# Opening the edge sums with a two-column product, and adding the experts' results by scatters onto the output

**Trace summary.** One profiled execution on the slowest core, in us unless ns is written; L12 is line 12 of the kernel. 1 busy time (PEld: TensorE's weight loads), 2 busy tenths in 40 slices (PEclk: granted clock), 3 DMA queues, 4 the chain that ended last, 5 costly groups with the idle time before them and its releaser, 6 DMA issues.

```text
span 1340.6 us, 18878 instructions
## 1 busy us (share of the span) xinstructions
PE 1134.3 (85%) x5370; PEld 843.8 (63%) x5371; DVE 486.0 (36%) x1731; ACT 351.7 (26%) x669; POOL 159.2 (12%) x176
## 2 busy tenths in 40 slices
PE   3666656639999999999999999999999639999970
PEld 0333333317565565656587888888888629999970
DVE  7898898831010101010103222312130444444434
ACT  0777777730111111111110000001000014444430
POOL 2101100100000000000004020211202022222220
PEclk9887887769999999999999999999999859999995
DMA  7233433466232423522376342434421562222218
GB/s 211 98 147 147 196 159 134 196 264 220 93 118 91 145 79 118 181 80 95 136 285 224 103 165 79 150 130 138 149 89 62 194 190 71 71 71 71 71 51 283
DMA packets 77294, 186.07 MB, mean 139 GB/s; under 512 B 11934, under 2 KB 50791, under 8 KB 75585
## 3 DMA queue, kind: packets, MB, share of 16 engines
q1 hardware_dynamic: 69842, 166.16, 35.3%
q0 software_dynamic: 6960, 19.31, 4.2%
q10 hardware_dynamic: 447, 0.00, 0.0%
HBM read 120.80 MB, written 64.64 MB: 138 GB/s over the span
## 4 chain that ended last, share of the span: by engine, by line
PE 76%; DVE 9%; issue 5%; DMA 4%; ACT 3%; SPq 1%; DVEq 1%; POOL 1%; POOLq 0%; ACTq 0%
PE psum L688 33%; PE psum L825 7%; PE psum L836 7%; PE psum L717 6%; PE psum L707 6%; PE psum L670 5%; DVE pick_m L957 5%; PE psum L754 3%; PE psum L699 3%; PE psum L691 1%; ACT strip L541 1%; DMA ring<-a_d 1%; ACT psum L518 1%; SPq L415 1%; DVEq L957 1%
## 5 line engine op out<-in xcount | busy, mean ns | idle before, releaser
L688 PE MATMUL psum<-ring,gp 128*128 128x512 f32 (+1 forms) x1400 | 324.1, 382 | 2.4 <-DVE diag_lo L983 1.9
L688 PEld LDWEIGHTS psum<-ring,gp 128*128 128x128 f32 x1400 | 247.1, 188 | 49.6 <-issue 2.8
L670 PE MATMUL psum<-pick_m,pick_s 128*128 128x400 f16 x616 | 159.4, 416 | 95.8 <-DVE pick_m L957 47.6
L670 PEld LDWEIGHTS psum<-pick_m,pick_s 128*128 128x128 f16 x616 | 84.5, 138 | 170.1 <-issue 159.6
L688 PE MATMUL psum<-ring,xp 128*128 128x512 f32 (+1 forms) x700 | 174.4, 397 | 18.4 <-DVE diag_lo L983 18.4
L957 DVE TENSOR_SCALAR pick_m<-col_h,key 128x400 f16<-128x400 f16 x616 | 159.5, 330 | 0.0
L688 PEld LDWEIGHTS psum<-ring,xp 128*128 128x128 f32 x700 | 125.7, 190 | 52.6 <-issue 29.7
L825 PEld LDWEIGHTS psum<-xbT,w_now 128*128 128x128 f32 x864 | 106.4, 194 | 4.9 <-ACT xbT L607 2.2
L825 PE MATMUL psum<-xbT,w_now 128*128 128x128 f32 x864 | 107.1, 278 | 1.5 <-DVE w_now L1148 1.0
L980 DVE SCALAR_TENSOR_TENSOR diag_f<-ident,scale,ring 128x128 f32<-128x128 f32 x50 | 25.3, 506 | 222.8 <-DMA ring<-a_d 221.7
L836 PE MATMUL psum<-we,hbT 128*128 x432 | 102.1, 380 | 0.0
(11 more groups left out here) (176 smaller groups left out, 859.9 us busy)
## 6 DMA issues: line engine op xcount, KB each, us to landing
ring<-a_d SPq DMA_DIRECT2D x60, 1280.0 KB, 5.6
a_d<-strip SPq DMA_DIRECT2D x12, 3200.0 KB, 9.0
we<-in_L_ffn_W_dram SPq DMA_DIRECT2D x2, 4096.0 KB, 21.0
xb<-rows_d SPq DMA_DIRECT2D x54, 129.0 KB, 2.1
g_d<-g_st POOLq DMA_DIRECT2D x11, 512.0 KB, 3.2
ys<-y_d SPq DMA_DIRECT2D x8, 640.0 KB, 8.9
ring<-a_d SPq DMA_DIRECT2D x10, 320.0 KB, 3.3
xp_f<-in_x_dram SPq DMA_DIRECT2D x1, 3072.0 KB
```

The source lines that it names most:

```text
L670: pe.matmul(psum[:, ds(off, MC)], pick_s[:, h, :, k], pick_m[:, h, k, :], start=False, stop=False, skip_group_check=True).then_inc(items_d ...
L688: mm = pe.matmul(to[:, 0:w], of, moving, start=(s == 0 and k == 0), stop=last and not mine)
```

**Timings so far.**

| what | before |
|---|---|
| time, median of 3 | 1344.29 us |
| the profiled execution's own time | 1342.33 us |
| its span, first to last instruction | 1340.6 us |
| busy: TensorE / weight loads / VectorE / ScalarE | 1134.3 / 843.8 / 486.0 / 351.7 us |
| mean granted TensorE clock | 0.927 of full speed |
| expert products in the chain of waits | up to 1298.2 us, then no more TensorE work |

**Task.**

```python
def _gin_agg(h, src, dst, eps, n_nodes):
    agg = jax.ops.segment_sum(h[src], dst, num_segments=n_nodes)
    return (1.0 + eps) * h + agg
...
h = _gin_agg(x, src, dst, eps1, n)
h = relu(h @ W1a + b1a); h = relu(h @ W1b + b1b)      # 256 -> 512 -> 512
h = _gin_agg(h, src, dst, eps2, n)
h = relu(h @ W2a + b2a); out = h @ W2b + b2b          # 512 -> 512 -> 256
...
gate_scores = x @ Wg + bg                             # 8 experts
_, idx = jax.lax.top_k(gate_scores, 2)
h = gelu(einsum('td,edh->teh', x, W1) + b1); y = einsum('ted', h, W2) + b2   # 256 -> 512 -> 256
out = (y * mask_of_the_two).sum(experts)
...
x = x + gnn(layernorm(x), edge_index, ...)
x = x + ffn(layernorm(x), ...)
```

**Modification.** In the edge matrix, ScalarE's clears go. Before each item's product TensorE runs a product of two columns with a zero operand and `start=True` into the two PSUM columns behind the 400 of the bank of the *next* target group (one more such product precedes the first item), and the item's own product then adds with `start=False`. ScalarE empties one bank per copy (200 copies of 128 x 400) in place of two. The table that TensorE's sequencer reads has 16 words a group in place of 8, and the wait before a group is on the copies of the emptied banks.

In the last part, the residual goes from `xs` to `out` block by block during the second graph layer (the last two blocks ahead of the load of the experts' weights, on the same queue), and each expert block is added to `out` by an indirect DMA with addition; padding rows fall outside the bounds and are dropped. A block's scatter waits until the scatter of two blocks earlier has landed, and for the one just before it where the expert changes. `y_d`, its read-back, the two additions and the final store are gone; the destination is the node's index alone, so the list's rows are one word shorter, and two additions to `dest` are gone.

```diff
@@ sync engine
+            def put_residual(b):
+                sp.wait_ge(x2_made, b + 1)
+                t0, n = b * BW, len(tiles_of(b))
+                if n == BW:
+                    sp.dma_start(out[t0 * P:(t0 + n) * P, :].rearrange("(t p) d -> p t d", p=P), xs[:, t0:t0 + n, :]).then_inc(out_put, 16)
+                else:
+                    sp.dma_start(out[t0 * P:N, :], xs[0:TAIL, t0, :]).then_inc(out_put, 16)
...
                         load_group(L, b, q)
+                        if L == 1 and 1 <= b < BLKS - 1 and q == QG - 1:
+                            put_residual(b - 1)
...
             sp.wait_ge(ring_used, 2 * BLKS * QG)
+            for b in range(BLKS - 2, BLKS):
+                put_residual(b)
             sp.dma_start(we1[:, :, :, :].rearrange("p e k n -> p (e k) n"),
...
-            for u in range(UB):
-                sp.wait_ge(block_put[u], middle * 16 + 32)
-            for g, (t0, t1, n) in enumerate(parts_out):
-                for k in range(2):
-                    r0 = k * NP + t0 * P
-                    sp.dma_start(ys[0:n, k, t0:t1, :],
-                                 y_d[r0:r0 + (t1 - t0 - 1) * P + n, :].rearrange("(t p) d -> p t d", p=n)).then_inc(ys_in[g], 16)
-            for g, (t0, t1, n) in enumerate(parts_out):
-                sp.wait_ge(summed, g + 1)
-                sp.dma_start(out[t0 * P:(t1 - 1) * P + n, :].rearrange("(t p) d -> p t d", p=n),
-                             xs[0:n, t0:t1, :]).then_inc(out_put, 16)
@@ GpSimd
-            with pool.Fori(0, middle + 2) as n:
+            pool.wait_ge(out_put, 16 * BLKS)
+            def add_rows(u):
+                pool.nop(nofuse=True)
+                pool.indirect_dma_start(out[:, :], bass.IndirectOffsetOnAxis(dest_i[:, u:u + 1], 0), yb[:, u, :], None,
+                                        bounds_check=N - 1, oob_is_err=False,
+                                        compute_op=ALU.add).then_inc(block_put[u], 16)
+            def other_expert(i, u):
+                landed = pool.value_load(put_upto[0:1, ds(i, 1)], min_val=16, max_val=16 * BTURNS)
+                pool.wait_ge(block_put[(u - 1) % UB], landed)
...
+            with pool.Fori(1, middle + 2) as n:
                 for u in range(UB):
                     pool.wait_ge(by_out, n * UB + (u + 1))
-                    pool.indirect_dma_start(y_d[:, :], bass.IndirectOffsetOnAxis(dest_i[:, u:u + 1], 0),
-                                            yb[:, u, :], None).then_inc(block_put[u], 16)
+                    pool.wait_ge(block_put[(u - 2) % UB], n * 16 + (16 if u == 2 else 0))
+                    other_expert(n * UB + u, u)
+                    add_rows(u)
@@ ScalarE
-            for p in range(NB // 2):
-                clear(p)
+            act.nop(nofuse=True).then_inc(evac, NB)
...
-                act.copy(strip[:, s % 2, :, c * DT:(c + 2) * DT].rearrange("p s (t d) -> p t s d", t=2),
-                         pair(p).rearrange("p t (s d) -> p t s d", d=DT)).then_inc(evac, 1)
-                if p + NB // 2 < ATILES // 2:
-                    act.wait_ge(evac, p + 1)
-                    clear(p)
+                act.copy(strip[:, s % 2, :, c * DT:(c + 1) * DT],
+                         bank[t % NB][:, 0:MC].rearrange("p (s d) -> p s d", d=DT)).then_inc(evac, 1)
@@ TensorE
+            def clear(at_bank, h, k):
+                pe.matmul(psum[:, at_bank], pick_s[:, h, :, k], zero_h[:, :], start=True, stop=True, skip_group_check=True)
+            clear(slice(MC, MC + 2), 0, 0)
             with pe.Fori(0, IGROUPS // 2) as n:
                 for h in range(2):
-                    for k in range(0, IG + 1, 4):
+                    for k in range(0, 2 * NB, 4):
                         pe.load(reg[k:k + 4], table[0:1, ds(n * 2 + h, 1), k:k + 4].rearrange("p g k -> p (g k)"))
                     pe.reg_alu(turn, reg[IG], 1, ALU.max)
-                    pe.wait_ge(bank_free, pe.snap(turn, min_val=1, max_val=ATILES // 2))
+                    pe.wait_ge(evac, pe.snap(turn, min_val=1, max_val=ATILES + 1))
                     pe.wait_ge(onehots, n * 2 + (h + 1))
                     for k in range(IG):
                         off = pe.snap(reg[k], min_val=0, max_val=(NB - 1) * 512)
+                        after_ = pe.snap(reg[NB + k], min_val=MC, max_val=(NB - 1) * 512 + MC)
+                        clear(ds(after_, 2), h, k)
                         pe.matmul(psum[:, ds(off, MC)], pick_s[:, h, :, k], pick_m[:, h, k, :], start=False, stop=False,
                                   skip_group_check=True).then_inc(items_done, 1)
```

More of the change, by code:

```diff
@@ L60, in gnn_moe_kernel @@
     BTURNS_MIN = -(-2 * N // (P * UB))
-    RW = D + 2
-    GT = 5
+    RW = D + 1
     assert H == 512 and D == 256 and E == 8 and TAIL > 0 and CTAIL > 0 and CFULL == CHUNKS - 1
@@ L85, in gnn_moe_kernel @@
         rows_d = nc.dram_tensor("rows_d", [(E * RB + 1) * P, RW], F32).ap()
-        y_d = nc.dram_tensor("y_d", [2 * NP + BLOCKS * P, D], F32).ap()
         w2b = sb("w2b", [P, KH, D])
@@ L118, in gnn_moe_kernel @@
         block_expert_i = sb("block_expert_i", [P, BLOCKS], I32)
-        dest = sb("dest", [P, 3, BLOCKS])
+        dest = sb("dest", [P, BLOCKS])
         dest_i = sb("dest_i", [P, UB], I32)
+        put_before = sb("put_before", [P, BTURNS, UB])
+        put_upto = sb("put_upto", [P, BLOCKS], I32)
         XPO = DIRECT * 2 * H * 4
@@ L149, in gnn_moe_kernel @@
         ones_h = at(o, "ones_h", [P, 2], F16)
-        zero = at(o + 32, "zero", [P, 1])
+        zero_h = at(o + 32, "zero_h", [P, 2], F16)
         o += 64
@@ L157, in gnn_moe_kernel @@
         o += IPAD * 2 + 16
+        table = at(o, "table", [P, IGROUPS, 2 * NB], I32)
+        o += IGROUPS * 2 * NB * 4 + 32
         assert IPAD * 4 % 32 == 0 and o <= XPO
@@ L172, in gnn_moe_kernel @@
         o = X2 + 20480
[L173 to L176, removed]
+        ends = at(o, "ends", [P, ATILES], I32)
+        o += ATILES * 4
         assert o <= X2 + TILES * D * 4
@@ L180, in gnn_moe_kernel @@
         row_ends = at(RING + IPAD * 4, "row_ends", [P, ATILES])
+        next_i = at(RING + IPAD * 8, "next_i", [P, IPAD], I32)
         assert RING + 2 * TILES * SW * 4 <= X2 - 18432
@@ L232, in gnn_moe_kernel @@
         assert o <= RING
-        ys = at(RING, "ys", [P, 2, TILES, D])
-        assert RING + 2 * TILES * D * 4 <= Z3 + 20544
         psum = ctx.enter_context(nc.psum_tensor("psum", [P, 8 * 512], F32))
@@ L243, in gnn_moe_kernel @@
             S("spans_made"), S("cols_made"), S("cols_read"), S("counted"), S("tables_made"))
-        onehots, items_done, bank_free, evac = S("onehots"), S("items_done"), S("bank_free"), S("evac")
+        onehots, items_done, evac = S("onehots"), S("items_done"), S("evac")
         strip_put = [S(f"strip_put{s}") for s in range(STRIPS)]
@@ L265, in gnn_moe_kernel @@
         block_put = [S(f"block_put{u}") for u in range(UB)]
-        ys_in = [S(f"ys_in{g}") for g in range(len(range(0, FULL, GT)) + 1)]
-        first_added, summed, out_put = S("first_added"), S("summed"), S("out_put")
+        out_put = S("out_put")
         dve, act_s, pool_s = S("dve"), S("act_s"), S("pool_s")
-        parts_out = [(t0, min(t0 + GT, FULL), P) for t0 in range(0, FULL, GT)] + [(FULL, TILES, TAIL)]
         CP = [P] * (CB - 1) + [CLAST]
@@ L339, in _ @@
                     sp.dma_start(to, of).then_inc(weights_in, 16)
-            sp.wait_ge(consts, 18)
+            sp.wait_ge(consts, 19)
             sp.dma_start(rows_d[E * RB * P:(E * RB + 1) * P, :], fill[:, :]).then_inc(fill_put, 16)
@@ L356, in _ @@
             for s in range(STRIPS):
-                sp.wait_ge(evac, min((s + 1) * (SW // DT), ATILES) // 2)
+                sp.wait_ge(evac, NB + min((s + 1) * (SW // DT), ATILES))
                 w = SW if s < STRIPS - 1 else SLAST
@@ L408, in _ @@
                     load_block(m, UB + u)
-            for u in range(UB):
-                sp.wait_ge(block_put[u], middle * 16 + 32)
-            for g, (t0, t1, n) in enumerate(parts_out):
-                for k in range(2):
-                    r0 = k * NP + t0 * P
-                    sp.dma_start(ys[0:n, k, t0:t1, :],
-                                 y_d[r0:r0 + (t1 - t0 - 1) * P + n, :].rearrange("(t p) d -> p t d", p=n)).then_inc(ys_in[g], 16)
-            for g, (t0, t1, n) in enumerate(parts_out):
-                sp.wait_ge(summed, g + 1)
-                sp.dma_start(out[t0 * P:(t1 - 1) * P + n, :].rearrange("(t p) d -> p t d", p=n),
-                             xs[0:n, t0:t1, :]).then_inc(out_put, 16)
-            sp.wait_ge(out_put, 16 * len(parts_out))
         @block.gpsimd
@@ L432, in _ @@
             pool.memset(ones_h[:, :], 1.0).then_inc(consts, 1)
-            pool.memset(zero[:, :], 0.0).then_inc(consts, 1)
+            pool.memset(zero_h[:, :], 0.0).then_inc(consts, 1)
             pool.iota(item_neg[:, :], [[-512, IPAD]], base=0, channel_multiplier=0, **f32).then_inc(consts, 1)
@@ L444, in _ @@
```

(88 more changed lines are left out.)

**Outcome.** The edit cost 10.5% of the run time.

The kernel takes 1485.91 us after the change (four runs, 1484.12 to 1487.04) against 1344.17 us before in the same comparison. The ratio is 1.1055 (95% interval 1.1036 to 1.1074): 10.6% slower. The forecast was 1294 us.

What follows compares the result with a forecast made beforehand. It took VectorE, and TensorE part of the time, to bound the item stage, and TensorE the expert loop at 3.7 us a block. The sum was 1344 - 33 - 23 + 6 = 1294 us, range 1263 to 1325.

Steps and rivals of the forecast that it cites:

- The item stage: Building the edge matrix, before the graph layers: clears go and evictions halve, a gain of 22 to 24 us.
- the 238 us: Item stage: forecast length after the change, 2.7 us for each of 88 groups, in place of 262 us.
- That ScalarE's clears were in the way: Item stage: the chain passes through an eviction of 0.83 us and a clear of 0.84; ScalarE would leave it.
- a floor of 211 us: Item stage: with ScalarE out of the chain, VectorE at about 2.4 us a group would allow 211 us.
- The price of the openings in the array: Item stage, TensorE: seven products with openings take 3.4 to 3.6 us at the low clock, 2 to 2.2 at full.
- That TensorE would be busy and hold a higher clock: Item stage: TensorE would be the limit part of the time, but busy then, and should hold a higher clock.
- The tail: End of the kernel: about 35.7 us of read-back, additions and store go; less the slower scatter, a gain of 33 us.
- the slower scatter: End of the kernel: an adding scatter takes up to twice the 2.40 us of a plain one to land.
- The one way to a slower kernel: Expert loop: adding scatters over 12 us, 54 blocks lose over 120 us, kernel near 1415 us; slower had chance 0.06.
- The later load of the experts' weights: Before the experts: the load waits for the last residual, 7 us after the last graph product; costs about 6 us.

Runs made afterwards that it cites:

- the expert part alone: The kernel before with only the early store of the residual and the adding scatters onto the output, item stage as before: 1321.75 us against 1344.52, ratio 0.9829.

**Why the prediction was wrong.**

**The main cause** is the time of TensorE's sequencer in the item stage. To know the bank that is to be opened, the change gives it two more register loads a group (+1.04 us) and a second address step an item (+0.92 us over seven items); 0.11 us of waiting for one-hots goes. That makes 4.58 us a group in place of 2.75, and over 88 groups 161 us, the growth that the stage shows (241.8 to 403.0 us). Two more register loads alone, put into the kernel before with nothing else, took 1427.3 us against 1345.0, the stage 325.9 us against 241.8. Taken from the changed kernel in turn, two of the four loads shortened the stage by 97.3 us (403.0 to 305.7), the second address step by 58.9 (to 246.8), and the opening products themselves by 5.4 (to 241.4). The whole kernel then took 1323.1 us, about the time of the expert part alone (1321.75 us).

**The item stage, forecast 23 us shorter, became 161 us longer: this step failed.** The forecast counted 2.7 us for each of 88 groups from the duration of the products, a second weight load and the clock, and had no term for the sequencer; a group took 4.58 us. The diff showed both costs: the loop over table words goes to 16 in place of 8, and each item has a second address taken from a register. The trace of before had the price of the first, 176 loads of 332 ns each, started 0.49 us apart with their address steps. Two more of them are 88 x 0.98 = 86 us, and that alone would have turned the forecast's sign. The base was wrong too: the 238 us were set against a stage of 262 us, which held 19 us behind the last item that the change does not touch. Against the 241.8 us of the items they would have been a gain of 4 us and not of 23.

**That ScalarE's clears were in the way, and that VectorE would set a floor of 211 us once they went: wrong.** The chain of waits passed again and again through an eviction of 0.83 us and a clear of 0.84, but with the clears gone, the evictions single, two register loads and no openings, the stage took 241.4 us against 241.8. VectorE's floor (2.4 us a group) was never reached, as the sequencer's steps add up to 2.75 us. A wait of TensorE is put down to the engine that ended last, and ScalarE had often just ended while the sequencer was still at its loads. The "issue" of 0.3 to 0.9 us behind each such clear was the sign: at 187.67 us of the trace of before, where the products really had waited for VectorE's one-hots, they started 0.13 us after the last of them. The rows of the trace of before, a clear first and then the one-hots:

```profile
157.38 0.84 ACT psum L518
158.22 0.94 issue
...
187.21 0.33 DVE pick_m L957
187.54 0.13 issue
187.67 0.56 PE psum L670 x2
```

**The price of the openings in the array was taken too high, and it hardly mattered.** The forecast had 0.85 to 1.05 us a group at the low clock (3.4 to 3.6 in place of 2.55). With the opening put into the item's own bank, so that it needs no address of its own, the step from item to item is 0.37 us in place of 0.33 at that clock, and 0.22 in place of 0.18 at the full one, so 0.3 us a group; and that kernel takes only 6.7 us more than one without openings, 0.08 us a group.

**That TensorE would be busy and hold a higher clock: wrong, though not shown to cost anything.** All 616 products of 400 columns took 497 to 542 ns after the change; before, 332 ns was the least and 541 the most. With the opening in the item's own bank, where the trace has the clock of the stage, such products took about 360 ns at the full clock and about 500 at half. So after the change these are the durations of the 1.2 GHz level throughout:

```profile
L691 PE MATMUL psum<-pick_m,pick_s x616: 497/501/542, 41.9 to 444.9; 128*128 128x400 f16 x154
```

```profile
L670 PE MATMUL psum<-pick_m,pick_s x616: 332/333/541, 38.5 to 280.3; 128*128 128x400 f16 x154
```

At that level seven pairs take 7 x 0.37 = 2.6 us of a group of 4.58; the array was not what the groups waited for. That no faster clock would have shortened the stage is argued from this and from the sequencer's records, not tried.

**The tail, forecast 33 us shorter, became 29.5 us shorter: right, a little too large.** The read-back of the results, the additions and the store are gone, 35.7 us. An adding scatter takes 3.55 to 3.8 us from issue to landing where a plain one took 2.4, and GpSimd 1.55 us to write it where it took 0.96. The last rows of the chain of waits after:

```profile
1468.73 3.55 DMA out_dram<-yb,dest_i
...
1474.43 1.55 POOL out_dram L490
```

The forecast gave the slower scatter 2.4 us, and it cost 1.2: from the start of the last product to its scatter's landing it is 6.5 us in place of 5.3. What the forecast left out is the end of the program. Once the last scatter has landed (1477.15 us), GpSimd's closing instruction runs for 4.56 us, and the span ends 5.0 us after the landing. Before, that instruction took 5.70 us, but beside the read-back, where it cost nothing:

```profile
L67 POOLq DRAIN  x1: 4562/4562/4562, 1477.4 to 1477.4; - x1
```

```profile
L68 POOLq DRAIN  x1: 5698/5698/5698, 1302.4 to 1302.4; - x1
```

GpSimd waited 92.9 us in all for the landing of earlier scatters, but the expert blocks kept TensorE's pace of 3.7 us, since two may be in flight. The one way to a slower kernel that the forecast described, adding scatters of over 12 us, did not come; the chance of 0.06 that it gave to "slower" had no place for the cause that made it so.

**The later load of the experts' weights, forecast to cost 6 us, cost 7.3: right in size, by a path that the forecast did not name.** The store of the last residual is issued at 1224.28 us, 6.2 us after the last graph product (the forecast had 7), and the two loads of weights (the second is L392) and that of a bias (L394) stand behind it on the same queue. What the experts then waited for was not the weights but the stores that fill the list's padding rows: they are issued behind the bias load, and landed at 1262.7 us:

```profile
1224.28 0.26 SPq L366
...
1225.00 5.75 SPq L392
1230.80 16.74 SPq L394
...
1256.62 6.05 DMA rows_d<-fill
```

Before, the first weight load was issued 0.1 us after the last graph product, the bias load held the queue for 14.8 us in place of 16.7, and the scatters of the nodes' rows landed last, at 1091.0 us.

With these two terms alone the forecast would have been 1317 us; the kernel with the expert part of the change alone took 1321.75 us.

**What to carry to other kernels.**

Where a loop takes addresses from registers, count the sequencer's own instructions a turn (register loads, address steps, branch) and add up their start-to-start times from the trace before the engines' busy time is looked at; if the sum is the period, the sequencer is the limit, however the waits are labelled. A wait that is put down to an engine which ended long before the waiting product starts, with "issue" in between, is a sign of that. Extra products that reuse an address already in hand were nearly free there (5 us for 616 of them), while one more address per item was not (59 us, and 84 to 97 us for the register loads).

A variant that computes wrong sums can do other work behind them. Here one run had 57 expert blocks in place of 54, 11 us; comparing the stage and the counts of its instructions, and not only the whole time, shows it.

**What the runs showed of the hardware that was not expected.**

A register load has two durations. In the kernel before, 125 of 176 loads took about 0.33 us and 51 more, 0.88 us on average; in the kernel after, 61 of 352 were long. At the start of 48 of those 51, and of 55 of those 61, DMA packets were moving, 14 to 15 at a time on average, and at the start of only 4 and 7 of the short ones that were made in the item stage. These are the stores of the strips of the edge matrix. The store issued at 56.7 us of the trace of before, for one, landed at 65.7, and the first long loads start at 57.5, 59.7, 60.8, 63.4 and 64.5 us. The long loads thus go together with the stores: 0.55 us more for each, 28 us of the stage before. That the stores cause them is read from this coincidence, not tried. The Trainium skill, page "DMA: Bandwidth & Descriptors", section "Latency and other measured facts", gives a floor of about 600 ns for a `tensor_load`; the rows here have 326 ns as the least and 0.49 us from one load to the next, so the floor is lower in this case.

A short product with a weight load of its own cost the sequencer no time that could be measured (0.77 us for the seven items with and without it), and the array 44 ns at the full clock (0.220 us from item to item against 0.176), with the opening in the item's own bank. The Trainium skill, page "TensorE: Matmul & The Clock Gate", section "Wait — 56ns, not 53.3ns?", says that the start-to-start time does not drop below about 25 ns however few columns a product has. The 44 ns lie above it, but hold a weight load too, and no run here has short products alone.

The row of the granted clock reads 1.00 for the whole item stage after the change, and the mean is given as 0.981, while every product there took 497 to 542 ns. The trace has no record of the clock before 468.2 us, and the stretch without a record is counted as full. Another execution of the same kernel, 1485.43 us long, has a mean of 0.833; counting half the clock up to 468.2 us and in the 57 us recorded as half gives 0.82, so that mean fits the products. Where products have the durations of the 1.2 GHz level, the products are to be believed.
